# The end of a multi-hot embedding kernel: VectorE looks at the check's final part, the verdict is written ahead of the last sum, and the last two loads are of 6 and 2 chunks

## The edit

The last slab's parts 3 and 4 hold 6 and 2 chunks in place of 4 and 4. ScalarE's third look is at the gathered words of parts 1 and 2 and its fourth at part 3. VectorE no longer ORs the final part into the gathered words: one `tensor_scalar` subtracts the pattern of 1, clips at 0 and accumulates into a fifth column of `worst`. TensorE sums five columns. Within the last `add_act`, between the reduction and the final multiply-add, VectorE waits for that sum and writes the verdict.

```diff
--- before.py
+++ after.py
@@ -53,7 +53,7 @@
 CHUNK_WORDS = P // 2
 FOLD = 4 * CHUNK_WORDS
 
-LAST_PARTS = [(0, 12), (12, 24), (24, 32), (32, 36), (36, 40)]
+LAST_PARTS = [(0, 12), (12, 24), (24, 32), (32, 38), (38, 40)]
 BLOCKS = 3
 DIR_DIR, ACT_ACT, ACT_GEN = 0, 1, 2
 HOTS = RATES + 1
@@ -100,7 +100,8 @@
         out_sb = sb("out_sb", [P, NB, E], F32)
         seen = sb("seen", [P, WORDS], U32)
         junk = sb("junk", [P, 12 * P], BF16)
-        worst = sb("worst", [P, 4], F32)
+        worst = sb("worst", [P, 5], F32)
+        over = sb("over", [P, (LAST_PARTS[-1][1] - LAST_PARTS[-1][0]) * P], BF16)
         ones_f = sb("ones_f", [P, 1], F32)
         minus_one = sb("minus_one", [P, 1], F32)
         wide = sb("wide", [1, 1], I32)
@@ -160,6 +161,7 @@
         act_inverted, act_summed, act_merged = sem("act_inverted"), sem("act_summed"), sem("act_merged")
         out_done = [sem(f"out_done_{i}") for i in range(2)]
         excess, verdict_mm, verdict = sem("excess"), sem("verdict_mm"), sem("verdict")
+        part_excess = sem("last_part_excess")
 
         wide_landed, wide_conv, wide_used = sem("wide_landed"), sem("wide_converted"), sem("wide_used")
         wide_tail_landed, wide_tail_conv = sem("wide_tail_landed"), sem("wide_tail_converted")
@@ -300,10 +302,10 @@
             look(0, part_bits(0))
             act.wait_ge(folded, 4)
             look(1, seen[:, 0:FOLD].bitcast(U16))
+            act.wait_ge(parts_step, 4)
+            look(2, seen[:, FOLD:2 * FOLD].bitcast(U16))
             act.wait_ge(last_landed[3], 16)
-            look(2, part_bits(3))
-            act.wait_ge(parts_step, 5)
-            look(3, seen[:, FOLD:2 * FOLD].bitcast(U16))
+            look(3, part_bits(3))
 
         @block.vector
         def _(dve):
@@ -379,11 +381,17 @@
                 nc.vector.scalar_tensor_tensor(out_sb[:, q, :], sums_dg[:, 1, :], inv_dg[:, 1, :], out_sb[:, q, :],
                                                ALU.mult, ALU.add).then_inc(dg_merged, 1)
 
-            def add_act(q):
+            def verdict_between():
+                dve.wait_ge(verdict_mm, 1)
+                nc.vector.tensor_scalar(wide[:, :], spare[0][0:1, 0, 0:1], 0.0, None, ALU.is_gt).then_inc(verdict, 1)
+
+            def add_act(q, between=None):
                 dve.wait_ge(act_mm, q + 1)
                 if q:
                     dve.wait_ge(act_merged, ACT_AHEAD + q)
                 summed_up(acts[q % 2], slice(0, 1), inv_act[:, :], sums_act[:, :, :], act_inverted, act_summed)
+                if between:
+                    between()
                 dve.wait_ge(act_inverted, q + 1)
                 dve.wait_ge(act_summed, q + 1)
                 dve.wait_ge(dg_merged, DG_AHEAD + 2 * q + 2)
@@ -440,13 +448,11 @@
             for i in range(2):
                 dve.wait_ge(parts_step, i + 2)
                 nc.vector.tensor_tensor(gathered, gathered, words(2, i), ALU.bitwise_or).then_inc(parts_step, 1)
+
             dve.wait_ge(last_landed[4], 16 * ROUNDS)
-            dve.wait_ge(parts_step, 4)
-            nc.vector.tensor_tensor(gathered, gathered, words(4, 0), ALU.bitwise_or).then_inc(parts_step, 1)
-            add_act(NB - 1)
-            dve.wait_ge(verdict_mm, 1)
-            nc.vector.tensor_scalar(wide[:, :], spare[0][0:1, 0, 0:1], 0.0, None, ALU.is_gt).then_inc(verdict, 1)
-
+            nc.vector.tensor_scalar(over[:, :], ring[:, RING - 1, LAST_PARTS[4][0] * P:].bitcast(U16), float(ONE_BITS), 0.0,
+                                    ALU.subtract, ALU.max, accum_out=worst[:, 4:5]).then_inc(part_excess, 1)
+            add_act(NB - 1, verdict_between)
             dve.wait_ge(verdict, 1)
             with dve.If(dve.value_load(wide[0:1, 0:1], min_val=0, max_val=1) == 1):
                 def whole(to, slots, step, base):
@@ -563,9 +569,12 @@
                                 last = mm(acts_q, 0, entries, c + W_STREAM)
                         last.then_inc(act_mm if s == SLABS - 1 else used, 1)
 
-            for i in range(4):
-                pe.wait_ge(excess, i + 1)
-                last = nc.tensor.matmul(spare[0][0:1, 0, 0:1], worst[:, i:i + 1], ones_f[:, :], start=i == 0, stop=i == 3)
+            for i in range(5):
+                if i < 4:
+                    pe.wait_ge(excess, i + 1)
+                else:
+                    pe.wait_ge(part_excess, 1)
+                last = nc.tensor.matmul(spare[0][0:1, 0, 0:1], worst[:, i:i + 1], ones_f[:, :], start=i == 0, stop=i == 4)
             last.then_inc(verdict_mm, 1)
 
             pe.wait_ge(verdict, 1)
```

## What the kernel has to compute

```
rate_emb      = emb_rate[rate_idx]                          # 2048 x 64
genre_emb     = (genre_idx    @ W_genre.T)    / genre_idx.sum(1)       # 25 columns
director_emb  = (director_idx @ W_director.T) / director_idx.sum(1)    # 2186 columns
actors_emb    = (actors_idx   @ W_actor.T)    / actors_idx.sum(1)      # 8030 columns
y = concat(rate_emb, genre_emb, director_emb, actors_emb) @ W_lin.T + b_lin   # 2048 x 64, f32
```

## Where the time went without the edit

| | |
|---|---|
| median of three runs | 211.52 us (211.39 to 212.15) |
| profiled execution's own time | 211.41 us |
| its span in the profile | 209.6 us |
| TensorE, VectorE, ScalarE busy | 75%, 66%, 10% of the span |
| chain that ended last: loads of the stream | 38% of the span |
| last part of the stream has landed | 206.10 us |
| VectorE's fold of that part | from 206.13 us, 0.43 us |
| mean granted TensorE clock | 0.892 |

### Profiler output for the unedited kernel

How to read it: one execution, slowest core, us unless ns; L and a number is a source line. 1 busy time by engine, 2 the same in 40 slices (tenths; PEclk the granted TensorE clock), 3 DMA queues, 4 the chain that set the end, 5 groups by cost and what they waited for, 6 DMA issues and landing times. The chain is left out here.

```text
span 209.6 us, 3520 instructions
## 1 busy us (share of the span) xinstructions
PE 157.7 (75%) x1484; PEld 141.6 (68%) x1484; DVE 138.5 (66%) x198; ACT 20.4 (10%) x38; POOL 13.2 (6%) x29
## 2 busy tenths in 40 slices
PE   0795595799999394987949195864939587599973
PEld 0485594699999383876939185754938477499972
DVE  2611189999999591937649192765829285599994
ACT  2060287200000000000000000000000000000043
POOL 6000000000110101010010101010110500000000
PEclk9996589699999878596999979997996969789999
DMA  7999999999999999999999999999999898999991
GB/s 209 275 288 263 247 203 231 207 210 224 207 230 207 230 203 234 195 242 195 231 203 234 199 219 219 215 224 207 231 199 238 191 246 191 209 215 207 212 239 35
DMA packets 4070, 45.42 MB, mean 217 GB/s; under 512 B 608, under 2 KB 992, under 8 KB 1888
## 3 DMA queue, kind: packets, MB, share of 16 engines
q0 software_dynamic: 3344, 41.95, 94.2%
q1 hardware_dynamic: 720, 3.39, 4.3%
HBM read 86.76 MB, written 0.52 MB: 416 GB/s over the span
## 5 line engine op out<-in xcount | busy, mean ns | idle before, releaser
L402 DVE TENSOR_TENSOR seen<-seen,ring 128x2560 uint32<-128x2560 uint32 x30 | 84.7, 2822 | 43.6 <-DMA ring<-x_stream 43.1
L489 PE MATMUL acts<-w_parts,ring 128*128 128x193 bf16 x1008 | 94.6, 255 | 1.8 <-SPq L200 1.7
L489 PEld LDWEIGHTS acts<-w_parts,ring 128*128 128x128 bf16 x1008 | 90.8, 101 | 3.5 <-SPq L200 2.3
L489 PE MATMUL dirgen<-w_parts,ring 128*128 128x193 bf16 (+1 forms) x304 | 41.1, 292 | 36.9 <-DMA ring<-x_stream 20.2
L489 PEld LDWEIGHTS dirgen<-w_parts,ring 128*128 128x128 bf16 (+1 forms) x304 | 31.1, 113 | 45.9 <-DMA ring<-x_stream 21.2
L291 ACT ACTIVATE junk<-ring,minus_one 128x1536 bf16<-128x1536 uint16 (+1 forms) x2 | 2.3, 1148 | 163.1 <-DMA ring<-x_stream 163.1
L226 POOL DMA_DIRECT2D ring<-x_stream x14 | 7.6, 546 | 132.0 <-DVE seen L402 84.9
L519 PE MATMUL acts<-lin_block,w 128*128 128x128 f32 x26 | 5.2, 352 | 4.5 <-DMA w<-w_pairs 4.5
L364 DVE TENSOR_REDUCE sums_dg<-dirgen 128x128 f32<-128x384 f32 x16 | 8.6, 537 | 0.0
L351 DVE TENSOR_TENSOR w_rest<-acts,w_parts 128x512 f32<-128x512 f32 (+1 forms) x4 | 2.4, 592 | 9.1 <-ACT w_parts L278 8.8
L519 PEld LDWEIGHTS acts<-lin_block,w 128*128 128x128 f32 x26 | 4.7, 264 | 4.7 <-DMA w<-w_pairs 4.7
(11 more groups left out here) (58 smaller groups left out, 69.5 us busy)
## 6 DMA issues: line engine op xcount, KB each, us to landing
ring<-x_stream POOLq DMA_DIRECT2D x14, 2560.0 KB, 38.6
ring<-x_stream POOLq DMA_DIRECT2D x2, 1280.0 KB, 38.0
w<-w_pairs SPq DMA_DIRECT2D x1, 2048.0 KB, 21.3
ring<-x_stream POOLq DMA_DIRECT2D x2, 640.0 KB, 34.8
ring<-x_stream POOLq DMA_DIRECT2D x2, 384.0 KB, 35.7
w<-w_pairs SPq DMA_DIRECT2D x1, 576.0 KB, 3.7
out<-out_sb SPq DMA_DIRECT2D x1, 480.0 KB, 6.0
ring<-x_stream POOLq DMA_DIRECT2D x1, 256.0 KB, 37.6
```

Of the source, the lines that this page charges most:

```text
L402: nc.vector.tensor_tensor(seen[:, :], seen[:, :], ring[:, n % RING, :].bitcast(U32), ALU.bitwise_or).then_inc(checked, 1)
L489: return nc.tensor.matmul(region[:, t, 0:MOVING], entries, w_parts[rows, slot, 0:MOVING], start=start, stop=False, skip_group_check=True)
```

## Timing with the edit

Run time stayed within half a per cent, up by 0.37%.

| | before | changed |
|---|---|---|
| median of 11 runs | 211.53 us | 212.11 us |
| ratio, 95% interval | | 1.0037 (1.0024 to 1.0049) |
| span of the profiled execution | 209.6 us | 210.3 us |
| the profiled execution's own time | 211.41 us | 212.09 us |

A forecast was written before the change was run, and what follows sets the result against it. Two short paths after the last landing at 206.10 us, verdict and last sum with store, set the end. The last sum's 0.63 us delay less SyncE's 0.2 us gave about +0.4 us: 211.9 us, range 211.2 to 212.5.

The forecast's parts named there:

- The main cause: At the kernel's end, the last sum waits behind the verdict, starting 0.63 us later, and so does the store.
- the way to be not slower: Gathered words 0.5 us earlier or last part later, hiding ScalarE's looks; last sum not held; 211.2 us.
- The verdict's small gain: Behind ScalarE's last look, matmuls and compare put the verdict at about 207.79 us rather than 207.83: 0.04 us gained.
- The estimate of 0.93 us for 768 elements: ScalarE's fourth look, estimated from 0.72 us for 512 elements and 1.57 for 1536; with its read ending near 207.36.
- SyncE's 0.2 us in hand: At the very end, SyncE, its store landed, waits 0.2 us for TensorE; this was taken off the store's delay.
- the verdict's branch: After the last landing: ScalarE's last look, two small matmuls, VectorE's compare; claimed to end after the last store's path.
- TensorE done earlier, with nothing waiting for it: Behind the last landing, TensorE has two chunks in place of four, so ends earlier; nothing waits there; no size given.

## Review

### Why the prediction was right, and which of its steps were off

**The main cause, as forecast.** The prediction was 211.9 us, slightly slower and within half a per cent; measured were 212.11 us against 211.53, ratio 1.0037 (1.0024 to 1.0049). It said that the verdict would come hardly earlier than before (0.04 us), since ScalarE's last look sets it, and that the last sum, now behind the verdict, would be late by 0.63 us and the last store with it. That is what happened, at 0.72 us: the last multiply-add moved from 207.21 to 207.93 us and the store's issue from 207.59 to 208.31. With the verdict written after the last sum again, and all else as changed, the kernel took 211.52 us; with only that order brought into the kernel before, it took 212.12. So the order is the whole loss, and the part sizes, the fifth column and VectorE's look are worth nothing that the times can show, either way (the ratio with the order put back was 1.0000, 0.9991 to 1.0009, so less than 0.2 us).

**Why the order is dear here.** VectorE's reduction ends at 207.22 us and ScalarE's last look at 207.50; TensorE's sum of the last two columns and the compare follow. When that look was left out (its six chunks unchecked), the verdict was ready by the time the reduction ended, and the order cost nothing: 211.51 us. The prediction named that state, ScalarE's looks hidden and the verdict right behind VectorE's look, as the way to be not slower, and put 211.2 us on it; the run, which left a look out where the prediction had it hidden, shows a tie with the kernel before (ratio 1.0004, 0.9995 to 1.0013), not a gain. The last sum started hardly earlier behind VectorE's look than with the order put back (1.15 us and 1.16 us).

**The verdict's small gain: off.** The prediction had the verdict 0.04 us earlier; its compare started 0.14 us later, at 207.82 in place of 207.68, so that 0.18 us were missed. They lie in three places. ScalarE's third look started at 205.56 us, 0.08 later than the 205.48 that the prediction took over from the kernel before: VectorE's ORs that gather its words ran 0.07 us later, as they did already at the second part (203.65 in place of 203.58), ahead of every instruction of VectorE that the change touches; the traces of the other four kernels have 203.54 to 203.76 there. The third look's read ended at 206.38 and the fourth look started at 206.47, 0.09 us behind it, where the prediction had put 0.03. And the compare started 0.32 us behind the fourth look's read (207.50 to 207.82), where it had been 0.28: four short matmuls stand there (0.24 us) in place of two (0.19), as the fifth column is summed behind the fourth, a term that the prediction put at nothing. The estimate of 0.93 us for 768 elements was met (0.94).

**SyncE's 0.2 us in hand: wrong in size.** The prediction took SyncE's final 0.2 us wait for TensorE as a sign that the verdict's branch ended last, and took 0.2 us off the loss. The program's last instructions tell how much it was; here are those of the kernel before, when each engine had come to the end of its own work (behind the durations, in ns, stand the first and last start, us):

```profile
L66 PEldq DRAIN  x1: 8/8/8, 209.0 to 209.0; - x1
L66 DVEq DRAIN  x1: 62/62/62, 209.3 to 209.3; - x1
L66 SPq DRAIN  x1: 7/7/7, 209.4 to 209.4; - x1
```

And of the changed kernel:

```profile
L66 PEldq DRAIN  x1: 8/8/8, 209.1 to 209.1; - x1
L66 DVEq DRAIN  x1: 63/63/63, 209.5 to 209.5; - x1
L66 SPq DRAIN  x1: 7/7/7, 210.1 to 210.1; - x1
```

The starts are rounded to 0.1 us; by the trace's own records, which are finer, TensorE was done at 209.04 us before, SyncE, behind the store, at 209.39, and VectorE, on the verdict's branch, last at 209.41. In the changed kernel it was 209.15 for TensorE, 209.57 for VectorE and 210.10 for SyncE. So the verdict's branch did end last before, as the prediction said, but by 0.02 us and not by 0.2, and on VectorE and not on TensorE. In all six traces GpSimd's first closing instruction starts 0.03 us behind the later of VectorE and SyncE, and the span ends 0.21 to 0.22 us behind that one. So most of SyncE's 0.2 us is the closing handshake of the engines, and not room. With the store alone held by 0.75 us (sums and verdict where they were), the kernel took 212.18 us in place of 211.51, that wait stayed 0.2 us, and the span grew by 0.71; the changed kernel's store came 0.72 us later and its span grew by 0.68. So the store had 0.04 us in hand by the spans, where the prediction had 0.2. Its sum, 0.63 less 0.2, was 0.43 us; 0.72 less 0.04 is what the spans show, 0.58 us what the medians show, and the interval of the ratio is 0.5 to 1.0 us. Both errors, of the delay and of the deduction, made the forecast too small; what held was the mechanism, and a range from 211.2 to 212.5 us.

**TensorE done earlier, with nothing waiting for it: wrong on both counts, and small.** With two chunks behind the last landing in place of four, TensorE was to be done sooner. But the six-chunk part landed later than the four-chunk part had, at 205.83 us in place of 205.46, so that its matmuls started at 205.91 in place of 205.54, and the last eight then ran in one stretch past the last landing. They ended at 206.76, and at 206.66 before (ends of matmuls are modelled in the profile). The last reciprocal does wait for them: it started 0.04 us behind their end in both kernels, after VectorE had stood idle for 0.19 us, and for 0.15 before. It came 0.61 us behind the start of VectorE's work on the final part, against 0.57 before. The run with only the order put back, which keeps these parts, had 0.65, and is no slower than the kernel before (ratio 1.0000, 0.9991 to 1.0009).

**What VectorE's look saves.** It is no shorter than the fold that it replaced: 0.42 us and an accumulator read of 0.08, which overlap and end 0.43 us behind the look's start, against 0.43. The Trainium skill, "VectorE: DVE Perf Modes", section "Two Vector instructions with no wait between them", says that an operation with an accumulator output is two instructions, the main one and the read; the trace agrees, with those two numbers. The look that was taken off ScalarE's tail (0.72 us behind the fold) came back as a longer look at the six chunks, 0.94 us, that starts 0.12 us earlier, at 206.47 in place of 206.59.

### What to carry to other kernels

When two short chains end a kernel and share an engine, put first on that engine the operation behind which the longer fixed time lies. Here that is the last sum: from its start to SyncE's end, with the store's 1.5 us, it is 2.16 to 2.17 us in the kernel before, in the changed one and with the order put back, and from the verdict's compare to VectorE's end 1.73 to 1.74. This is one kernel; no other was run. Moving a flag's write ahead was free here, to within 0.3 us, only when its inputs were there already; ask which engine sets the flag, and shorten that engine's work first. Before counting a wait at the very end as room, look when each engine came to its end, to the hundredth of a microsecond: a wait that stays the same when its supposed releaser is earlier or later belongs to the closing handshake.

### What the runs showed of the hardware that was not expected

The end of this program costs a fixed time behind the last store. In the kernel before, the 32 KB store was issued at 207.59 us, landed 1.5 us later, and the span ended at 209.63; from the store's issue to the end it is 1.99 to 2.00 us in the four traces where SyncE came in last, and 2.03 to 2.04 in the two where VectorE, behind the verdict, came in 0.02 to 0.03 us after it. The Trainium skill, "DMA: Bandwidth & Descriptors", section "Anatomy of one DMA — SWDGE (gpsimd) path", puts about 2.0 us of fixed cost on a transfer issued from GpSimd, most of it the confirmation that the last byte has landed; this store, from SyncE's queue, took 1.5 us with its data, so the trace is below that figure. No run here issues this store from GpSimd.

The profile's chain of waits need not end with what ended last. In the changed kernel it ends with the last multiply-add, which started at 207.93 us, although the store behind it landed at 209.84 and SyncE came in last. In the kernel before it ends with the verdict's compare at 207.68, while the store's path ended within 0.02 us of the verdict's. In both traces the chain ends with the last instruction of a compute engine; the store's landing and the engines' ends have to be read beside it.
